# Attention steps on one core: the new sequence's projections first, and the last weighing one step later

## The chip, the cores and the metric

The kernel runs on one core of a Trainium2 chip, as one launch. Times are device microseconds (us) of that core, from the first instruction to the last.

## The reference

Six layers follow each other on x (16 sequences of 512 tokens, 128 channels): a feed-forward layer with LoRA experts, attention, the first layer again, a layer with gated experts, gated linear attention, and the experts again. The change is in the attention layer:

```python
qkv = jnp.einsum('bsi,oi->bso', x, W_qkv)          # x: layer norm of the input
Q, K, V = to_heads(split(qkv, 3))                  # 16 heads of 8
Q, K = apply_rope(Q), apply_rope(K)
scores = einsum('bhqd,bhkd->bhqk', Q, K) / sqrt(8)
attn = softmax(where(causal, scores, -inf), axis=-1)
out = einsum('bhqk,bhkd->bhqd', attn, V)
return einsum('bsi,oi->bso', out, W_o)             # added to the layer's input
```

## The kernel before

`attention_stage` (line 483) is written in raw Bass: each engine has a program of its own, in the order of the code, and semaphores join them. No scheduler moves anything. Each of the 16 sequences s is one **step**, and a step has 44 **units** j. A unit is one PSUM bank of scores (up to 128 x 512), for one head or for 2 or 4 heads of narrower tiles; units 0 to 21 are the first 8 heads, 22 to 43 the others.

In unit j TensorE makes two products (`products`, line 839, masks in line 848): the transposed scores of sequence s, which ScalarE turns into `probs` by an exponential (line 791), and the scores of sequence s+1, of which VectorE takes the row maxima (`row_max`, line 1043). TensorE can start unit j only when exponential j-2 is done, since the exponentials have two banks.

Between the units lies the rest of the work, at units that a table of numbers names (lines 514 to 517: E_ for TensorE, A_ for ScalarE, V_ for VectorE; work named j stands behind unit j, exponential j or row maximum j of that engine):

- **weigh(g)** (line 955): probs times values for four heads, g = 0 to 3, behind units 14, 24 and 36; group 3 stands behind the loop over the units, thus behind unit 43. It waits for the exponentials that it reads.
- **read_o / end_of** (lines 781, 768): ScalarE copies a group's result out of PSUM; **turn_o / turn_last_o** (969, 886): TensorE transposes it; **normalise** (1056, 1058): VectorE divides it.
- **turn_tokens, tokens_of, project_out, add_out** (894, 772, 900, 1067): the finished sequence is transposed, copied, projected and added to x.
- **moments, inverse_std, normalise_x, turn** (1013 to 1018, 684, 1023, 813): layer norm and transposition of sequence s+2; ScalarE copies the result to `xT` (741).
- **project(0), project(1), values** (823 and 824, 829): its query, key and value projections; VectorE's `rotate` (1033, 1035) reads the first two, ScalarE's `read_v` (745) the third. GpSimd's `split` (693 to 699) cuts queries and keys into three bf16 parts, SP's `write` and `stack` carry them through DRAM into the operands of the scores.
- **split_maxima, turn_maxima, read_maxima, maxima**: the row maxima are split on GpSimd (710 to 716), transposed on TensorE (879), copied by VectorE (1050) and put beside the queries by SP's DMA; half 0 is wanted at unit 0 of the next step, half 1 at unit 22.

One PSUM bank, `ps_a`, serves the turned x, the projections, the values, the turned maxima and the tokens; another, `ps_b`, the second half of the projections, the turned groups and the output projection.

## Time and profile before

| | us |
|---|---|
| median of 3 runs | 2614.56 |
| lowest and highest run | 2610.34, 2615.21 |
| the profiled execution | 2616.45 |
| span of its trace | 2614.7 |
| of it the attention stage's steps | about 198 to 980 |

The span is that of the instructions in the trace; the time of an execution is longer by what lies around them (here 1.75 us). TensorE is busy for 2112.2 us of the span, VectorE for 1906.7, ScalarE for 1430.8 and GpSimd for 1284.8, over stages with different limits. A timeline row gives a start, a duration, the engine and line, the tiles written and read, and in brackets how long the engine was idle before and what ended that. The granted clock is a share of TensorE's full 2.4 GHz.

### The profile page before, as it was taken

The numbers are of one execution on the slowest core, as the hardware profiler recorded it, in microseconds if no ns is written. First come the engines' busy times: TensorE is split into PE (matmuls) and PEld (weight loads), VectorE is DVE, ScalarE is ACT, GpSimd is POOL, SyncE is SP. The second block draws the span as 40 slices with busy tenths as digits, with TensorE's granted clock in tenths as the row PEclk, the third lists the DMA queues.
The fourth block names the chain that finished last, engine by engine and source line by source line (L and its number), as shares of the span: only waits on it lengthen the run. The fifth ranks groups of instructions, "written<-read, shape, count | busy, mean of one in ns | idle before, by whom it ended". The sixth has DMA issues, their size and how long they took to land. (4 is left out here: it accounts for less than half of the span.)

```text
span 2614.7 us, 50653 instructions
## 1 busy us (share of the span) xinstructions
PE 2112.2 (81%) x15620; PEld 1559.3 (60%) x15620; DVE 1906.7 (73%) x5089; ACT 1430.8 (55%) x2918; POOL 1284.8 (49%) x1209
## 2 busy tenths in 40 slices
PE   6668887887888876689979999298997899799990
PEld 5634444444444445567767887177776777678870
DVE  6676666666666666689867777288887898677775
ACT  4305555555555555577756666255453777566660
POOL 2242322322422424538874667377775388746661
PEclk8758999999999998889999999599999899999995
DMA  2021121121121124401135675110101011357657
GB/s 70 18 85 63 63 75 63 62 75 62 62 78 59 65 79 135 157 10 39 46 135 191 237 239 195 57 30 24 31 9 37 9 39 46 131 197 241 233 194 193
DMA packets 146722, 250.55 MB, mean 96 GB/s; under 512 B 20306, under 2 KB 100228, under 8 KB 136031
## 3 DMA queue, kind: packets, MB, share of 16 engines
q1 hardware_dynamic: 128350, 213.90, 24.7%
q0 software_dynamic: 18176, 34.14, 3.9%
q8 instruction: 111, 1.82, 0.3%
q14 instruction: 85, 0.69, 0.1%
HBM read 165.20 MB, written 85.63 MB: 96 GB/s over the span
## 5 line engine op out<-in xcount | busy, mean ns | idle before, releaser
L1043 DVE TENSOR_REDUCE attn_rowmax<-psum 128x1 f32<-128x512 f32 (+3 forms) x748 | 448.6, 635 | 237.7 <-PE psum L848 236.5
L791 ACT ACTIVATE attn_probs<-psum 128x512 f32<-128x512 f32 (+1 forms) x704 | 374.2, 562 | 389.0 <-PE psum L848 381.6
L839 PE MATMUL psum<-attn_qs,attn_ks 51*128 51x512 bf16 (+3 forms) x1024 | 256.1, 316 | 73.4 <-ACT attn_probs L791 68.1
L839 PE MATMUL psum<-attn_ks,attn_qs 48*128 48x512 bf16 (+3 forms) x1088 | 276.1, 324 | 7.5 <-DVE attn_rowmax L1043 5.6
L1361 POOL DMA_INDIRECT experts_answers<-ffn1a_y_rows,ffn1a_out_row x156 | 164.2, 1053 | 113.4 <-ACT ffn1a_y_rows L1431 73.5
L1361 POOL DMA_INDIRECT experts_answers<-ffn1b_y_rows,ffn1b_out_row x156 | 157.0, 1006 | 119.5 <-ACT ffn1b_y_rows L1431 81.7
L848 PE MATMUL psum<-attn_mask_qk 64*128 64x64 bf16 (+2 forms) x1496 | 195.4, 213 | 0.0
L839 PEld LDWEIGHTS psum<-attn_qs,attn_ks 51*128 51x128 bf16 x1024 | 82.5, 98 | 169.4 <-ACT attn_probs L791 101.2
L1729 DVE TENSOR_TENSOR ffn1a_hl<-ffn1a_h,ffn1a_hh 128x1024 fp32r<-128x1024 f32 x142 | 174.0, 1225 | 11.0 <-issue 0.4
L1729 DVE TENSOR_TENSOR ffn1b_hl<-ffn1b_h,ffn1b_hh 128x1024 fp32r<-128x1024 f32 x142 | 174.0, 1225 | 10.9 <-issue 0.4
L848 PE MATMUL psum<-attn_mask_kq 64*128 64x64 bf16 (+2 forms) x1408 | 181.2, 209 | 0.0
L1933 POOL TENSOR_TENSOR gla_state<-gla_state,gla_qT 128x512 f32<-128x512 f32 x128 | 160.8, 1277 | 41.5 <-DVE gla_state L2168 40.9
L1350 POOL DMA_INDIRECT experts_slots<-ffn1b_xs,ffn1b_rows x128 | 153.1, 1196 | 38.5 <-issue 38.5
L1350 POOL DMA_INDIRECT experts_slots<-ffn1a_xs,ffn1a_rows x128 | 152.1, 1188 | 38.3 <-issue 38.3
L955 PE MATMUL psum<-attn_probs,attn_v_aug 128*32 128x512 f32 (+3 forms) x2048 | 151.1, 436 | 13.4 <-ACT attn_probs L791 13.4
L848 PEld LDWEIGHTS psum<-attn_mask_qk 64*128 64x128 bf16 x1496 | 143.4, 101 | 25.2 <-issue 7.7
L2168 DVE TENSOR_TENSOR_SCAN gla_state<-psum,gla_pT 128x512 f32<-128x512 f32 x128 | 148.9, 1203 | 8.9 <-ACT gla_pT L1972 5.8
L693 POOL TENSOR_TENSOR attn_qparts<-attn_q_rot,attn_q_rot_sin 128x512 bf16<-128x512 f32 x18 | 22.8, 1269 | 264.4 <-DVE attn_q_rot_sin L1035 264.4
L848 PEld LDWEIGHTS psum<-attn_mask_kq 64*128 64x128 bf16 x1408 | 129.8, 99 | 35.5 <-issue 1.6
L2051 PEld LDWEIGHTS psum<-gla_w_orep,gla_state 128*128 128x128 f32 x1088 | 130.9, 194 | 13.4 <-issue 7.7
L2051 PE MATMUL psum<-gla_w_orep,gla_state 128*128 128x128 f32 x1088 | 134.1, 277 | 4.1 <-POOL gla_state L1933 4.1
L1727 DVE CAST ffn1b_hh<-ffn1b_h 128x1024 fp32r<-128x1024 f32 x142 | 100.3, 706 | 48.4 <-ACT ffn1b_h L1405 48.2
(424 smaller groups left out, 6292.4 us busy)
## 6 DMA issues: line engine op xcount, KB each, us to landing
ffn1a_w_ring<-experts_packed SPq DMA_DIRECT2D x39, 1026.5 KB, 5.1
ffn1b_w_ring<-experts_packed SPq DMA_DIRECT2D x39, 1026.5 KB, 5.1
attn_qs<-attn_spread SPq DMA_DIRECT2D x72, 192.0 KB
attn_ks<-attn_spread SPq DMA_DIRECT2D x72, 192.0 KB
ffn1a_x_in<-experts_slots SPq DMA_DIRECT2D x39, 264.0 KB, 4.9
ffn1b_x_in<-experts_slots SPq DMA_DIRECT2D x39, 264.0 KB
gla_answers<-experts_answers SPq DMA_DIRECT2D x32, 256.0 KB, 3.0
ffn1b_h<-experts_answers SPq DMA_DIRECT2D x16, 512.0 KB, 5.5
```

The lines of the kernel that those rows point to most:

```text
L791: act.activation(probs[:, j % RING, 0:n], ps_exp[j % 2][:, 0:n], ACT.Exp, scale=SCALE).then_inc(exp_ready, 1)
L839: last = pe.matmul(out[:, a * n:(a + 1) * n], stationary[k][r * ROWS:r * ROWS + rows, at, tile_of(w)], moving[k][r * ROWS:r * ROWS + rows, ...
L848: return pe.matmul(tile, table[rows, part, 0:P], along(table[rows, part, P:P + ROWS], 1, len(heads)), start=False, stop=(part == 1))
L955: last = pe.matmul(ps_o[32 * hh:32 * hh + 32, kt * P:N], v_aug[k][:, kt, 4 * g + hh, :], probs[:, l, at:at + n], start=(kt == 0), stop=(kt ...
L1043: dve.tensor_reduce(rowmax[:, NT - 1 - w, h:h + len(heads)], score_bank(n, j)[:, 0:len(heads) * width_of(w)].rearrange("p (a c) -> p a c", ...
L1350: pool.indirect_dma_start(out=ex.slots[:, :], out_offset=bass.IndirectOffsetOnAxis(ap=rows[:, g, k, at:at + 1], axis=0), in_=xs[:, r % XS_ ...
L1361: pool.indirect_dma_start(out=ex.answers[:, :], out_offset=bass.IndirectOffsetOnAxis(ap=out_row[:, j % OUT_RING, t:t + 1], axis=0), in_=y_ ...
L1727: dve.tensor_copy(hh[:, u % 2, cs, :], h[:, u % 2, cs, :])
L1729: dve.tensor_tensor(hl[:, u % 2, cs, :], h[:, u % 2, cs, :], hh[:, u % 2, cs, :].bitcast(F32), ALU.subtract).then_inc(split_ready, 1)
L1933: pool.tensor_tensor(state[k][:, v, :], state[k][:, v, :], qT[k][:, :], ALU.mult).then_inc(term_ready, 1)
L2051: last = pe.matmul(ps_o[:, t, :], state[1 - k][:, v, t * P:(t + 1) * P], w_orep[:, v, :] if v < DH else w_o[:, :], start=(v == 0), stop=(v ...
L2168: dve.tensor_tensor_scan(state[k][:, v, :], bank, pT[k][:, :], 0.0, ALU.add, ALU.mult).then_inc(dv_used, 1)
```

## The change

Three things, all in the attention stage:

- **The order in a step.** The new sequence's transposition and projections move from units 10 to 20 to units 3 to 12; the end of the sequence before (its last transposition, tokens and output projection) moves from units 3 to 8 to units 12 to 18, and the turned maxima of half 1 from unit 4 to unit 13. ScalarE's and VectorE's parts move with them. Moments are taken behind row maximum 0 rather than 1, and x is normalised behind 2 rather than 6.
- **The last weighing** of a sequence stands behind unit 1 of the next step, rather than behind unit 43 of its own.
- **Waits that follow from it.** `turn_maxima(1)` waits for `v_read` (the values are in its bank), `turn_last_o` for both rotations of the keys, and group 0's `turn_o` for the residual add. GpSimd takes the inverse deviation ahead of the split of the maxima, and SP writes the queries ahead of the maxima's DMA, and the first stack ahead of the maxima of the next sequence.

```diff
-    E_MAXIMA, E_LAST_O, E_TOKENS, E_OUT, E_TURN, E_Q, E_K, E_V, E_HALF = 4, 3, 6, 8, 10, 12, 16, 20, 29
-    A_TOKENS, A_TURN, A_V = 7, 11, 22
-    V_MAXIMA, V_LAST_O, V_NORM, V_OUT, V_Q, V_K, V_HALF_READ = 5, 4, 6, 9, 13, 17, 31
+    E_WEIGH, E_TURN, E_Q, E_K, E_V, E_LAST_O, E_MAXIMA, E_TOKENS, E_OUT, E_HALF = 1, 3, 5, 8, 12, 12, 13, 16, 18, 27
+    A_LAST_O, A_VALUES, A_TURN, A_V, A_TOKENS = 2, 6, 4, 13, 17
+    V_NORM, V_Q, V_K, V_LAST_O, V_MAXIMA, V_OUT, V_HALF_READ = 2, 6, 9, 13, 14, 19, 29
...
+                    write(0, k, s + 3)
                     maxima(1, k, s)
-                    write(0, k, s + 3)
                     write(1, k, s + 3)
+                    sp.wait_ge(exp_psum, s * UNITS + RING)
+                    stack(0, k, s + 3)
                     maxima(0, 1 - k, s + 1)
-                    for f in range(2):
-                        sp.wait_ge(exp_psum, s * UNITS + (f + 1) * UNITS // 2)
-                        stack(f, k, s + 3)
+                    sp.wait_ge(exp_psum, s * UNITS + UNITS)
+                    stack(1, k, s + 3)
...
+                    inverse_std(i * 2 + (k + 3))
                     split_maxima(1, i * 2 + k)
-                    inverse_std(i * 2 + (k + 3))
...
-                        if j == 0:
+                        if j == A_LAST_O:
                             end_of(s)
-                        if j == 2:
+                        if j == A_VALUES:
                             values(1 - k)
...
-                    pe.wait_ge(x_done, count)
+                    pe.wait_ge(x_done, count - (1 if count > 2 else 0))
...
             def turn_maxima(f, n):
+                if f == 1:
+                    pe.wait_ge(v_read, n + 3)
...
                 pe.wait_ge(o_read, s * 4 + 2)
+                if s < NB:
+                    pe.wait_ge(rope_read, (s + 3) * 4)
...
                     else:
-                        pe.wait_ge(rope_read, (s + 3) * 4)
+                        pe.wait_ge(x_done, s + 3)
...
+                    if j == E_WEIGH and s > 0:
+                        weigh(s - 1, GROUPS - 1)
...
-                weigh(GROUPS - 1)
+            weigh(NB - 1, GROUPS - 1)
...
-                        if j == 1:
+                        if j == 0:
                             moments((s + 2) * NT)
```

Behind the value projection TensorE has, in the kernel before, unit 21 (two narrow heads: L839 the two products, L848 the masks) and then the transposition of group 0:

```order
L829 MATMUL psum<-attn_w_v,attn_xT 128x128 [waits attn_rope_read]
L829 MATMUL psum<-attn_w_v,attn_xT 128x128 x3
L839 MATMUL psum<-attn_qs,attn_ks 128x256 [waits attn_exp_ready]
L839 MATMUL psum<-attn_qs,attn_ks 128x256
L839 MATMUL psum<-attn_ks,attn_qs 128x256 [waits attn_max_read]
L839 MATMUL psum<-attn_ks,attn_qs 128x256
L848 MATMUL psum<-attn_mask_kq 128x2x64
L848 MATMUL psum<-attn_mask_qk 128x2x64
L848 MATMUL psum<-attn_mask_kq 128x2x64
L848 MATMUL psum<-attn_mask_qk 128x2x64
L969 MATMUL psum<-ident,attn_oT 128x128 [waits attn_rope_read,attn_o_read]
L969 MATMUL psum<-ident,attn_oT 128x128 x3
```

In the changed kernel (where these lines are L830, L840, L849) the transposition of group 3 (L891) stands there, then unit 13, and then the turned maxima (L882) with the wait for the copied values:

```order
L830 MATMUL psum<-attn_w_v,attn_xT 128x128 [waits attn_rope_read]
L830 MATMUL psum<-attn_w_v,attn_xT 128x128 x3
L891 MATMUL psum<-ident,attn_oT 128x128 [waits attn_rope_read,attn_o_read]
L891 MATMUL psum<-ident,attn_oT 128x128 x3
L840 MATMUL psum<-attn_qs,attn_ks 128x512 [waits attn_exp_ready]
L840 MATMUL psum<-attn_ks,attn_qs 128x512 [waits attn_max_read]
L849 MATMUL psum<-attn_mask_kq 128x64
L849 MATMUL psum<-attn_mask_qk 128x64
L849 MATMUL psum<-attn_mask_kq 128x64
L849 MATMUL psum<-attn_mask_qk 128x64
L882 MATMUL psum<-attn_ident_b,attn_mparts 128x128 [waits attn_mparts_ready,attn_v_read]
L882 MATMUL psum<-attn_ident_b,attn_mparts 128x128 x3
```

The turned maxima stood behind unit 4 before, without that wait.

On VectorE, at the head of a step, this follows the moments before (L1043 row maxima, L1056 and L1058 the division of group 3; an ISA row only loads registers or waits):

```order
L1018 TENSOR_SCALAR attn_var_eps<-attn_mv 128x4
L1040 ISA
L1043 TENSOR_REDUCE attn_rowmax<-psum 128x1 [waits attn_score_psum]
L1040 ISA
L1043 TENSOR_REDUCE attn_rowmax<-psum 128x1 [waits attn_score_psum]
L1040 ISA
L1043 TENSOR_REDUCE attn_rowmax<-psum 128x1 [waits attn_score_psum]
L1055 ISA
L1056 RECIPROCAL attn_inv<-psum 128x16 [waits attn_oT_psum]
L1058 TENSOR_TENSOR attn_o_tok<-psum,attn_inv 128x4x32
L1040 ISA
L1043 TENSOR_REDUCE attn_rowmax<-psum 128x1 [waits attn_score_psum]
```

In the changed kernel (row maxima L1050, normalised x L1030):

```order
L1025 TENSOR_SCALAR attn_var_eps<-attn_mv 128x4
L1047 ISA
L1050 TENSOR_REDUCE attn_rowmax<-psum 128x1 [waits attn_score_psum]
L1047 ISA
L1050 TENSOR_REDUCE attn_rowmax<-psum 128x1 [waits attn_score_psum]
L1028 ISA
L1030 ISA [waits attn_rstd_ready]
L1030 REGISTER_ALU
L1030 TENSOR_SCALAR attn_xn<-x,attn_mv,attn_rstd 128x128
```

Two row maxima are left between the moments and the normalised x; group 3's division and the copy of the maxima have moved behind row maxima 13 and 14.

## Rows read from the trace of the kernel before

**Rows 1.** one step by busy time: PE, PEld, DVE, ACT, POOL, clock, DMA
```profile
541.00:590.00 49.00, 39.61 (x500) 22.30 (x499) 33.78 (x73) 26.84 (x53) 14.70 (x19) 0.97 0.21 68
```

**Rows 2.** timeline of ScalarE's line 768, once a step, the 2nd and 16th
```profile
248.53 0.59 ACT L768 ACTIVATE attn_oT<-psum 128x512 f32<-128x512 f32 x1
...
930.92 0.59 ACT L768 ACTIVATE attn_oT<-psum 128x512 f32<-128x512 f32 x1
```

**Rows 3.** TensorE's waits in one step: us in total, times, longest us
```profile
PE psum L839 <- ACT attn_probs L791: 4.3, 10, 0.5
PE psum L894 <- DVE attn_mT L1050: 1.5, 1, 1.5
...
PE psum L955 <- ACT attn_probs L791: 0.8, 1, 0.8
PE psum L900 <- ACT attn_o_tokT L772: 0.7, 1, 0.7
```

**Rows 4.** TensorE by microsecond: busy us (instructions), granted clock, DMA share, GB/s
```profile
546.00:547.00 1.00, 0.05 (x2) 1.00 0.01 4
551.00:552.00 1.00, 1.00 (x11) 0.50 0.00 0
573.00:574.00 1.00, 0.52 (x14) 1.00 0.16 54
```

**Rows 5.** TensorE's timeline: start us, duration us, line, out<-in, xcount [idle before]
```profile
540.85 0.39 PE L839 MATMUL psum<-attn_qs,attn_ks 51*128 51x512 bf16 x1
...
549.55 1.94 PE L900 MATMUL psum<-attn_w_o,attn_o_tokT 128*128 128x128 f32 x8 [0.73 <-ACT attn_o_tokT L772]
...
553.03 0.69 PE L813 MATMUL psum<-ident,attn_xn 128*128 128x128 f32 x4
...
555.44 1.12 PE L823 MATMUL psum<-attn_xT,attn_w_proj 128*128 128x512 f32 x2 [0.88 <-ACT attn_xT L741]
...
557.36 0.39 PE L839 MATMUL psum<-attn_qs,attn_ks 51*128 51x512 bf16 x1
...
565.56 1.16 PE L829 MATMUL psum<-attn_w_v,attn_xT 128*128 128x128 f32 x8 [0.87 <-DVE attn_k_rot_sin L1035]
...
567.68 0.39 PE L839 MATMUL psum<-attn_qs,attn_ks 51*128 51x512 bf16 x1
...
586.76 2.36 PE L955 MATMUL psum<-attn_probs,attn_v_aug 128*32 128x512 f32 x32 [0.83 <-ACT attn_probs L791]
589.05 0.39 PE L839 MATMUL psum<-attn_qs,attn_ks 51*128 51x512 bf16 x1
...
589.34 0.38 PE L839 MATMUL psum<-attn_ks,attn_qs 48*128 48x512 bf16 x1
```

**Rows 6.** ScalarE's timeline
```profile
568.76 0.59 ACT L745 ACTIVATE attn_v_new<-psum 128x512 f32<-128x512 f32 x1
...
585.62 1.08 ACT L791 ACTIVATE attn_probs<-psum 128x512 f32<-128x512 f32 x2 [0.54 <-PE psum L848]
```

**Rows 7.** VectorE's timeline
```profile
542.78 0.86 DVE L1013 BATCH_NORM_STATS2 attn_stats<-x 128x6 f32 x4
...
547.77 1.09 DVE L1023 TENSOR_SCALAR attn_xn<-x,attn_mv,attn_rstd 128x128 f32 x4
...
559.68 0.68 DVE L1035 TENSOR_TENSOR attn_q_rot_sin<-psum,attn_sin 128x512 f32<-128x512 f32 x1
...
587.18 0.29 DVE L1058 TENSOR_TENSOR attn_o_tok<-psum,attn_inv 128x128 f32<-128x128 f32 x1
```

**Rows 8.** GpSimd's timeline
```profile
544.41 1.02 POOL L684 TENSOR_TENSOR attn_rstd<-attn_var_eps,minus_half 128x4 f32<-128x4 f32 x1 [4.11 <-DVE attn_var_eps L1018]
560.54 1.27 POOL L693 TENSOR_TENSOR attn_qparts<-attn_q_rot,attn_q_rot_sin 128x512 bf16<-128x512 f32 x1 [15.11 <-DVE attn_q_rot_sin L1035]
...
565.58 1.16 POOL L699 TENSOR_TENSOR attn_qparts<-attn_q_rot,attn_qparts 128x512 bf16<-128x512 f32 x1
```

**Rows 9.** line 823: duration of one in ns, min/median/max, first and last start
```profile
L823 PE MATMUL psum<-attn_xT,attn_w_proj x72: 592/697/1222, 131.1 to 950.4; 128*128 128x512 f32 x72
```

More of the change, by code:

```diff
@@ L940, in exponent_mask, with weigh @@
                         last.then_inc(exp_psum, 1)
-                def weigh(g):
+                def weigh(s, g):
                     f, of = g // 2, g % 2
@@ L954, in weigh @@
                             l, at = fills[4 * of + hh]
-                            last = pe.matmul(ps_o[32 * hh:32 * hh + 32, kt * P:N], v_aug[k][:, kt, 4 * g + hh, :],
+                            last = pe.matmul(ps_o[32 * hh:32 * hh + 32, kt * P:N], v_aug[s % 2][:, kt, 4 * g + hh, :],
                                              probs[:, l, at:at + n], start=(kt == 0),
@@ L958, in weigh @@
                     last.then_inc(pv_done, 1)
-                weigh_at = {f * RING + G_END[of] + 2: 2 * f + of for f in range(2) for of in range(2)}
+                weigh_at = {f * RING + G_END[of] + 2: 2 * f + of for f in range(2) for of in range(2) if 2 * f + of < GROUPS - 1}
                 def turn_o(g):
@@ L979, in _ @@
                         score_mask(s + 1, j, part)
+                    if j == E_WEIGH and s > 0:
+                        weigh(s - 1, GROUPS - 1)
                     if j in weigh_at:
-                        weigh(weigh_at[j])
-                    if j == E_MAXIMA:
-                        turn_maxima(1, s)
-                    if j == E_LAST_O:
-                        turn_last_o(s)
-                    if j == E_TOKENS:
-                        turn_tokens(s)
-                    if j == E_OUT:
-                        project_out(s)
+                        weigh(s, weigh_at[j])
                     if j == E_TURN:
@@ L997, in _ @@
                         values(s + 3)
+                    if j == E_LAST_O:
+                        turn_last_o(s)
+                    if j == E_MAXIMA:
+                        turn_maxima(1, s)
+                    if j == E_TOKENS:
+                        turn_tokens(s)
+                    if j == E_OUT:
+                        project_out(s)
                     if j == E_HALF:
@@ L1094, in _ @@
                         row_max(s + 1, j)
-                        if j == 1:
+                        if j == 0:
                             moments((s + 2) * NT)
-                        if j == V_MAXIMA:
-                            read_maxima(1, s)
-                        if j == V_LAST_O:
-                            normalise(o_heads, channels_of(3), s * 4 + 2)
                         if j == V_NORM:
                             normalise_x((s + 2) * NT, s + 3)
-                        if j == V_OUT:
-                            add_out(s)
                         if j in (V_Q, V_Q + 1):
@@ L1108, in _ @@
                             rotate(1, s + 3, (j - V_K,))
+                        if j == V_LAST_O:
+                            normalise(o_heads, channels_of(3), s * 4 + 2)
+                        if j == V_MAXIMA:
+                            read_maxima(1, s)
+                        if j == V_OUT:
+                            add_out(s)
                         if j in V_O:
```

## The prediction

> **What bounds the kernel now.** The change touches the attention stage alone, so I read that stage alone. First, one step's busy times: in 49 us TensorE is busy for 39.61, VectorE for 33.78, ScalarE for 26.84 and GpSimd for 14.70 [rows 1]. No engine is full. Sixteen steps follow each other, and between the 2nd and the 16th the same ScalarE copy moves from 248.53 to 930.92 us, 48.74 us a step [rows 2]. Second, what TensorE waits for: ten times for an exponential (4.3 us together), once for the turned maxima (1.5 us), once before the last weighing for the exponential of unit 43 (0.8 us) [rows 3]. TensorE runs its program in order, so a step is its work plus its waits, and what has to be judged is where a wait ends. Third, its clock: 1.00 of the full level (2.4 GHz) nearly everywhere, but 0.50 (1.2 GHz) right behind the emptiest place of the step, where TensorE is busy for 0.05 us of a microsecond and the waits of 1.5 us (maxima) and 0.7 us (copied tokens) follow each other [rows 3, 4]. So a wait here can cost twice: its own length, and a slower clock for what follows.
>
> **The step that I walk through.** I take the step whose unit 0 starts at 540.85; the next unit 0 is at 589.05, 48.20 us later [rows 5]. Time t below is counted from the moment at which TensorE could start unit 0 if the weighing of group 3 did not stand ahead of it, which is when the exponential of unit 42 ends. The two last exponentials run from 585.62 to 586.70, so unit 42's ends near 586.16 [rows 6], and with 0.05 us for the signal t = 0 is 586.21, or 538.01 in the step shown. Unit 22 (the second half of the heads) starts at 567.68 [rows 5], t = 29.7. From unit 22 on, both programs do the same in the same order but for one 0.4 us transposition that moves by two units, so the comparison is: when does unit 22 start now?
>
> Of the 29.7 us the low clock has a part. The output projection with units 9 and 10 takes from 549.55 to 553.03, 3.5 us [rows 5]. At full clock the value projection, eight matmuls of the same shape, takes 1.16, and a unit 0.29 (from 589.05 to 589.34) [rows 5]; that makes 1.74, so the low clock costs 1.7 us, and unit 22 would start at t = 28.0 without it. The average step is 0.54 longer than this one, since in some steps the low clock lasts longer; 1.7 + 0.54 = 2.2 us is what the low clock now costs a step.
>
> **What the change removes.** (a) The weighing's wait for the exponential of unit 43. (b) The waits of units 2 and 3 for exponentials, up to 0.5 us each [rows 3], since the weighing (2.29 us, from 586.76 to 589.05 [rows 5]) now stands ahead of them and ScalarE catches up meanwhile. (c) The wait for the turned maxima: between their transposition (unit 13) and the tokens (unit 16) now stands a whole weighing.
>
> **What it adds, walked through at full clock.** Unit 0 starts at 0, unit 1 waits for exponential 43 and starts at 0.54, the weighing runs from 0.95 to 3.2, units 2 and 3 end at 3.9.
>
> The transposition of the new sequence waits for VectorE's normalised x. VectorE is still busy with group 2's normalisation, which ends at 587.47 (587.18 and 0.29 [rows 7]), t = 1.26. Then come row maximum 0, the moments (from 542.78 [rows 7] to GpSimd's start on them at 544.41 [rows 8], 1.5 us and the signal) and row maxima 1 and 2, in which GpSimd's inverse deviation (1.02 us) is hidden: 1.26 + 0.6 + 1.5 + 0.6 + 0.6 = 4.5, and the normalisation of 1.09 us [rows 7] ends at 5.6. TensorE **waits 1.8 us** from 3.9 to 5.7. In the kernel before, the moments came at unit 1 and the transposition at unit 10.
>
> Transposition, units 4 and 5: 6.85. Then the copy of xT behind exponential 4, as now: the query projection starts at 7.8 and, at 1.92 us (555.44 to 557.36 [rows 5]), ends at 9.7.
>
> The key projection needs both query rotations read. From the end of the query projection at 557.36 to the end of the second rotation at 560.36 [rows 5, 7] there are 3.0 us; here 2.7, since units 6 and 7 are 0.15 narrower each. Before, a weighing of 2.3 us filled that time. Now only units 6 to 8 do, which end at 11.0: it starts at 12.45, a **wait of 1.4 us**. It ends at 14.4. Units 9 to 12 end at 16.4, the key rotations at 17.25, and the value projection starts at 17.3, a wait of 0.9 as now.
>
> Value projection and group 3's transposition end at 19.1, unit 13 at 19.45. The transposition of the maxima shares its PSUM bank with the values and now waits for their copy. ScalarE does that behind exponential 13: 19.6 + 0.55 + 0.59 (568.76 [rows 6]) = 20.7, a **wait of 1.25 us**. With the maxima, unit 14 and weighing 0 it is 23.7; units 15, 16 and the tokens end at 24.95. The output projection starts at 26.75, since two ScalarE copies, group 0 and the tokens, now stand behind exponentials 16 and 17: a wait of 1.15 instead of 0.7. It ends at 27.9, and the units 19 to 21, with 0.45 us for exponential 19 and 0.3 for the residual add ahead of group 0's transposition, bring **unit 22 to t = 30.15**.
>
> So at full clock a step grows from 28.0 to 30.15 in its first half, +2.2 us: what (a) to (c) save is spent on four new waits.
>
> **Off the path.** GpSimd now takes the deviation ahead of the maxima, which the sum above counts. Its query split lasts 6.2 us (560.54 to 566.74 [rows 8]), from 12.45 to 18.7; SP's query write, three DMA issues, now stands ahead of the turned maxima, but begins 3.8 us before these are ready (22.5), so they are not held up and have some 7 us to land before unit 22 needs them. The key split ends at 24.9; the stacks are wanted a whole step later. I cost these at nothing. If the maxima landed late, unit 22 would wait by just that time.
>
> **The clock.** This is the term with no row of its own. The pauses ahead of the query projection (1.8 and 0.9 us, with 1.2 us of work between them) are longer than the two that bring 0.50 now (1.5 and 0.7), and the 1.4 us ahead of the key projection follow soon. Now the low clock falls on the output projection; then it falls on the projections. A projection matmul has taken up to 1222 ns against 592 [rows 9], so a projection of 1.92 us gains 1.9 at half clock. Lower bound: no fall, 0. Upper bound: query, key and value projections all at half clock, 1.9 + 1.9 + 1.1 = 4.9. I take the query projection whole and half of the key's, 1.9 + 1.0 = 2.9, nearer to the upper part because the pauses come one behind the other.
>
> The Trainium skill speaks against this change here: "TensorE: Matmul & The Clock Gate", section on psum-queue depth-cycling, says that frequent small idle gaps between groups of matmuls are enough to make the clock swing. In this trace the gaps of at most half a microsecond ahead of the units [rows 3] leave 1.00 in the second half of the step [rows 4], and the fall stands behind the longer ones. By that rule the low clock would hold over all the waits of the first half, which is the rival "long fall" below; by the rows alone, over the part that I took.
>
> **Sum.** Per step 2.2 + 2.9 - 2.2 = +2.9 us; over 16 steps +46. The profiled execution took 2616.45 us (span 2614.7), 1.9 above the median of the runs, so 2662 there and 2660 on the scale of the median.
>
> **Rivals.**
> *No fall.* The new pauses are spread out and the clock stays at 1.00: 2.2 - 2.2 = 0 per step, 2615 us, no measurable change. For it: no single pause of the walk is longer than 1.8 us. Against: the place that brings 0.50 now has no longer one.
> *Long fall.* Once low, the clock finds no full stretch until the weighing behind unit 14: 2.2 + 4.9 - 2.2 = +4.9 per step, 2693 us. For it: in the first 15 us each run of work is followed by a pause. Against: at half clock the work itself fills pauses.
> *Faster: the wait for x is hidden.* The 1.8 us exist only because TensorE is at the first transposition at t = 3.9 and VectorE at 5.6. If TensorE comes there later than 5.6 for a reason that I do not see, or VectorE begins its moments 1.8 us earlier, the largest pause goes, and with it the fall ahead of the query projection; with a half-slow key projection (1.0) left, 2.2 - 1.8 + 1.0 - 2.2 = -0.8 per step, 2602 us. For it: VectorE is busy for only 33.78 of 49 us [rows 1], so it has time to be ahead. Against: it too works in order, and in the new order unit 0 comes while group 2's normalisation is still due.
>
> **How the numbers follow.** Forecast 0.52, long fall 0.20, no fall 0.15, x hidden 0.13. Predicted: 2660. The walk itself may be off by 0.6 us a step, 10 us. For 8 in 10 the range takes in the forecast and reaches close to the two neighbours, 2618 to 2692. 0.2% is 5 us, about what a measurement of this kernel can tell from no change. Faster 0.15 (x hidden, and a sliver of no fall), within 0.2% 0.10, slower 0.75.
>
> **What would show it.** In the changed trace: TensorE's longest waits per step should be for attn_xn, for attn_q_rot_sin and for attn_v_new, at 1.8, 1.4 and 1.25 us; the wait for attn_mT and the weighing's wait for the exponential should be gone; 0.50 should lie on the query and key projections and no longer on the output projection; a step should take 51 to 52 us. I am wrong if the clock stays at 1.00 there, if units 2 and 3 still wait, or if one of the three waits is below half its size.

## The result, and the profile after

The changed kernel takes 2655.29 us (median of 4 runs, 2652.58 to 2662.69), the kernel before 2614.59 beside it: a ratio of 1.0161, interval 1.0140 to 1.0182. It is slower by 40.7 us; 2660 had been predicted. The profiled execution took 2652.58 us, its span is 2650.8.

One step of the changed kernel by busy time, with the columns of [rows 1]:

```profile
660.00:711.00 51.00, 40.04 (x488) 21.55 (x488) 33.37 (x71) 26.26 (x53) 14.69 (x19) 0.93 0.19 63
```

Against [rows 1] TensorE is busy for 0.43 us longer, the other engines for a little less; the clock is 0.93 in place of 0.97. One step differs from the next: over the 14 steps counted below TensorE's mean is 40.43 us against 39.68, and no other engine's differs by more than 0.25. ScalarE's copy that stands once in a step (L768 before, L769 now), the 2nd and the 16th:

```profile
249.34 0.59 ACT L769 ACTIVATE attn_oT<-psum 128x512 f32<-128x512 f32 x1
...
966.62 0.59 ACT L769 ACTIVATE attn_oT<-psum 128x512 f32<-128x512 f32 x1
```

A step takes (966.62 - 249.34) / 14 = 51.23 us against 48.74 [rows 2]. That is 2.49 more, 39.9 in 16 steps: the whole difference lies here. TensorE's waits over these 14 steps (us in total, times, longest), where [rows 3] has one step:

```profile
PE psum L840 <- ACT attn_probs L792: 49.8, 147, 0.5
PE psum L814 <- DVE attn_xn L1030: 27.1, 14, 2.1
PE psum L882 <- ACT attn_v_new L746: 16.4, 14, 1.2
PE psum L824 <- DVE attn_q_rot_sin L1042: 16.2, 14, 1.3
PE psum L905 <- ACT attn_o_tokT L773: 13.5, 14, 1.0
PE psum L830 <- DVE attn_k_rot_sin L1042: 11.6, 14, 0.9
PE psum L824 <- ACT attn_xT L742: 10.9, 14, 0.8
PE psum L974 <- DVE x L1074: 4.0, 14, 0.3
```

The list has no wait for `attn_mT` and none of the weighing (L960 now). The new ones are per step: normalised x 27.1 / 14 = 1.94, copied values 1.17, query rotations 1.16. The wait for the copied tokens grows to 0.96 from 0.7 [rows 3]. The steps come in two kinds by turns, one with 1.75 us for x, like the step below, and one with 2.12. TensorE by microsecond, with the columns of [rows 4]:

```profile
659.00:660.00 1.00, 0.05 (x4) 1.00 0.36 139
...
663.00:664.00 1.00, 1.00 (x2) 0.50 0.00 0
...
670.00:671.00 1.00, 1.00 (x2) 0.50 0.00 0
```

The emptiest microsecond is now the wait for x, and 0.50 lies on the query and the key projection. TensorE's timeline of the same step:

```profile
660.79 0.66 PE L814 MATMUL psum<-ident,attn_xn 128*128 128x128 f32 x4 [1.74 <-DVE attn_xn L1030]
...
662.84 2.08 PE L824 MATMUL psum<-attn_xT,attn_w_proj 128*128 128x512 f32 x2 [0.84 <-ACT attn_xT L742]
...
664.71 1.53 PE L825 MATMUL psum<-attn_xT,attn_w_proj 128*128 128x512 f32 x2
...
668.92 1.88 PE L824 MATMUL psum<-attn_xT,attn_w_proj 128*128 128x512 f32 x2 [1.25 <-DVE attn_q_rot_sin L1042]
...
670.60 1.91 PE L825 MATMUL psum<-attn_xT,attn_w_proj 128*128 128x512 f32 x2
...
675.59 1.16 PE L830 MATMUL psum<-attn_w_v,attn_xT 128*128 128x128 f32 x8 [0.92 <-DVE attn_k_rot_sin L1042]
...
684.63 1.16 PE L905 MATMUL psum<-attn_w_o,attn_o_tokT 128*128 128x128 f32 x8 [0.96 <-ACT attn_o_tokT L773]
```

The query projection takes 3.40 us (662.84 to 664.71 + 1.53) and the key projection 3.59, where one took 1.98, from start to end, at full clock in the kernel before (1.92 up to the start of the next unit [rows 5]); the value projection is at full clock (1.16), and the output projection is back at 1.16 from 1.94. In all 14 steps the query projection is slow (3.28 to 3.79 us); the key projection takes 3.00 to 3.78 us in ten of them and 1.98 in four.

### The profile page after: what moved, and what is told of

Same layout as the page of the kernel before. It is cut to its first block and busy times, and to the rows that moved or that the text cites. A ratio compares the mean times of both kernels' runs of the same rounds, so it can differ in the third digit from the quotient of the medians.

```text
span 2650.8 us, 50685 instructions
## 1 busy us (share of the span) xinstructions
PE 2114.7 (80%) x15620; PEld 1545.6 (58%) x15620; DVE 1908.6 (72%) x5089; ACT 1427.3 (54%) x2918; POOL 1306.1 (49%) x1209
## 5 line engine op out<-in xcount | busy, mean ns | idle before, releaser
L1050 DVE TENSOR_REDUCE attn_rowmax<-psum 128x1 f32<-128x512 f32 (+3 forms) x748 | 450.2, 637 | 274.6 <-PE psum L849 269.1
L840 PE MATMUL psum<-attn_qs,attn_ks 51*128 51x512 bf16 (+3 forms) x1024 | 254.0, 313 | 63.4 <-ACT attn_probs L792 57.5
L840 PE MATMUL psum<-attn_ks,attn_qs 48*128 48x512 bf16 (+3 forms) x1088 | 274.5, 321 | 6.9 <-DVE attn_rowmax L1050 5.7
L1368 POOL DMA_INDIRECT experts_answers<-ffn1a_y_rows,ffn1a_out_row x156 | 172.5, 1106 | 104.3 <-ACT ffn1a_y_rows L1438 62.5
L1368 POOL DMA_INDIRECT experts_answers<-ffn1b_y_rows,ffn1b_out_row x156 | 164.6, 1055 | 111.0 <-ACT ffn1b_y_rows L1438 71.1
L849 PE MATMUL psum<-attn_mask_qk 64*128 64x64 bf16 (+2 forms) x1496 | 192.3, 210 | 0.0
L840 PEld LDWEIGHTS psum<-attn_qs,attn_ks 51*128 51x128 bf16 x1024 | 80.0, 95 | 181.3 <-ACT attn_probs L792 103.7
L685 POOL TENSOR_TENSOR attn_rstd<-attn_var_eps,minus_half 128x4 f32<-128x4 f32 x18 | 18.3, 1018 | 334.9 <-DVE attn_var_eps L1025 334.9
L849 PE MATMUL psum<-attn_mask_kq 64*128 64x64 bf16 (+2 forms) x1408 | 177.7, 206 | 0.0
L849 PEld LDWEIGHTS psum<-attn_mask_qk 64*128 64x128 bf16 x1496 | 143.0, 101 | 20.9 <-issue 8.6
L849 PEld LDWEIGHTS psum<-attn_mask_kq 64*128 64x128 bf16 x1408 | 131.7, 98 | 38.4 <-issue 3.7
L960 PE MATMUL psum<-attn_probs,attn_v_aug 128*32 128x512 f32 (+3 forms) x2048 | 151.1, 436 | 0.8 <-ACT attn_probs L792 0.8
L1734 DVE CAST ffn1a_hh<-ffn1a_h 128x1024 fp32r<-128x1024 f32 x142 | 99.9, 704 | 46.8 <-ACT ffn1a_h L1412 46.8
```

Of the source, the lines that this page charges most:

```text
L840: last = pe.matmul(out[:, a * n:(a + 1) * n], stationary[k][r * ROWS:r * ROWS + rows, at, tile_of(w)], moving[k][r * ROWS:r * ROWS + rows, ...
L849: return pe.matmul(tile, table[rows, part, 0:P], along(table[rows, part, P:P + ROWS], 1, len(heads)), start=False, stop=(part == 1))
L960: last = pe.matmul(ps_o[32 * hh:32 * hh + 32, kt * P:N], v_aug[s % 2][:, kt, 4 * g + hh, :], probs[:, l, at:at + n], start=(kt == 0), stop ...
L1050: dve.tensor_reduce(rowmax[:, NT - 1 - w, h:h + len(heads)], score_bank(n, j)[:, 0:len(heads) * width_of(w)].rearrange("p (a c) -> p a c", ...
L1368: pool.indirect_dma_start(out=ex.answers[:, :], out_offset=bass.IndirectOffsetOnAxis(ap=out_row[:, j % OUT_RING, t:t + 1], axis=0), in_=y_ ...
L1734: dve.tensor_copy(hh[:, u % 2, cs, :], h[:, u % 2, cs, :])
```

## The experiments

Ratios are to the kernel before on the same chip. A "mean step" is the average over the 14 steps from the 2nd to the 16th copy in the one execution that was profiled. The kernel before took 2614.59 to 2620.36 us beside the runs, so mean steps of different runs can be off against each other by up to 0.4 us.

### How much is waiting, how much is clock

Useless matmuls on constants (`fill`, 384 columns each) stand in TensorE's longer pauses, once in the changed kernel and once in the one before. They write to PSUM banks that are free there, and change no result. With the clock at 1.00 (0.99 in the kernel before, where two steps still have a fall) the difference of the two is that of the waits alone.

```diff
+            def fill(bank, count):
+                for _ in range(count):
+                    pe.matmul(bank[:, 0:2 * (P + ROWS)].rearrange("p (a c) -> p a c", a=2), ident_b[:, :],
+                              mask_qk[:, :, :], start=True, stop=True)
...
                     if j == E_TURN:
+                        pe.wait_ge(mT_ready, s * 2 + 1)
+                        fill(ps_a, 9)
                         turn(s + 3)
                     if j == E_Q:
+                        pe.wait_ge(o_read, s * 4 + 2)
+                        fill(ps_o, 4)
                         project(0, s + 3)
```

In the changed kernel it is 9, 4, 7, 4, 6 and 5 of them ahead of the turn, the three projections, the maxima and the output projection:

> The changed kernel with useless bf16 matmuls (9, 4, 7, 4, 6, 5 of 384 columns) put into six of TensorE's waits: ahead of the transposition of x, the query, key and value projections, the turned maxima and the output projection. They write banks that are free there, and are sized a little below the waits. The length of the waits stays, the clock should not fall. Theory (the clock costs about 2.2 us a step in both kernels, the waits at full clock the rest): 35 us less than the changed kernel, 2620 us, steps of 49.0 us. If the clock were the whole of the loss and the waits nothing: below 2600. If the clock costs nothing, because the waits absorb it: 2655 or a little more.

In the kernel before, 8, 4, 4 and 4 ahead of the tokens, the output, the query and the value projection:

> The kernel before with useless matmuls of the same kind in four of its waits (8 ahead of the tokens, 4 ahead of the output, query and value projections). Theory: its clock costs 2.0 us a step too, so 33 us less, 2582 us, steps of 46.7 us; the difference to the filled changed kernel is then the waits alone, 2.3 us a step or 37 us. If the clock costs nothing: 2615 us or a little more.

Measured: 2612.61 us, ratio 0.9971 (0.9950 to 0.9992), for the changed kernel with fill; 2587.85, 0.9860 (0.9827 to 0.9893), for the kernel before with fill. The mean steps are 48.17 and 46.73. TensorE between 250 and 900 us of the changed kernel with fill, clock in the fourth column:

```profile
250.00:900.00 650.00, 585.26 (x7023) 1.00 0.20 68
```

So the waits alone cost 48.17 - 46.73 = 1.44 a step, the low clock costs the kernel before 48.74 - 46.73 = 2.0 and the changed one 51.23 - 48.17 = 3.06. Without the two steps that still fall (47.52 and 47.27) a step of the kernel before with fill takes 46.62 in the mean; by that the waits cost 1.55 and its clock 2.12. These two falls stand in the second half of a step, where nothing is filled, behind waits of half a microsecond for exponentials; the first begins on group 1's transposition, which takes 1.11 us where it takes 0.66 at full clock:

```profile
509.32 0.33 PE L839 MATMUL psum<-attn_qs,attn_ks 51*128 51x384 bf16 x1 [0.48 <-ACT attn_probs L791]
...
510.63 1.11 PE L974 MATMUL psum<-ident,attn_oT 128*128 128x128 f32 x4
```

A fill that lasts longer than its pause would make these steps too long. It does not: steps with a clock of 1.00 take 47.97 to 48.37 us in the run that fills one pause alone (below) and 47.98 to 48.38 here, and in the kernel before the output projection starts 2.03 us behind the tokens' transposition without fill and 2.02 with it.

ScalarE's timeline shows where in the step the 1.44 lie. The changed kernel with fill: exponentials 42 and 43, then 22 of the next step (first of three):

```profile
437.19 1.09 ACT L792 ACTIVATE attn_probs<-psum 128x512 f32<-128x512 f32 x2 [0.53 <-PE psum L849]
...
468.49 1.73 ACT L792 ACTIVATE attn_probs<-psum 128x512 f32<-128x512 f32 x3 [0.80 <-PE psum L849]
```

The same of the kernel before with fill:

```profile
474.37 1.09 ACT L791 ACTIVATE attn_probs<-psum 128x512 f32<-128x512 f32 x2 [0.54 <-PE psum L848]
...
503.60 0.60 ACT L791 ACTIVATE attn_probs<-psum 128x512 f32<-128x512 f32 x1 [0.47 <-PE psum L848]
```

From the end of exponential 43 to the start of exponential 22 it is 468.49 - 438.28 = 30.21 against 503.60 - 475.46 = 28.14: the first half grows by 2.07. In a step of the other kind, with the longer wait for x, it is 30.58, which makes 2.25 in the mean. That is more than the 1.44 to 1.55 of the whole step, so the rest must come back in the second half, and there it is. ScalarE copies a group behind exponential 26 and again behind 38; in the kernel before:

```profile
572.94 0.60 ACT L781 ACTIVATE attn_oT<-psum 128x512 f32<-128x512 f32 x1
...
583.12 0.60 ACT L781 ACTIVATE attn_oT<-psum 128x512 f32<-128x512 f32 x1
```

and in the changed kernel:

```profile
693.30 0.60 ACT L782 ACTIVATE attn_oT<-psum 128x512 f32<-128x512 f32 x1
...
702.82 0.60 ACT L782 ACTIVATE attn_oT<-psum 128x512 f32<-128x512 f32 x1
```

That is 10.18 against 9.52 us, 0.66 less. It is 9.52 in all 16 steps of the changed kernel, and 10.18 to 10.20 in 15 of the 16 before. TensorE's rows of that stretch name the cause. Before, units 25, 29, the transposition of half 0's maxima, unit 30 and the two products of unit 36:

```profile
571.59 0.39 PE L839 MATMUL psum<-attn_qs,attn_ks 51*128 51x512 bf16 x1
...
573.98 0.33 PE L839 MATMUL psum<-attn_qs,attn_ks 51*128 51x384 bf16 x1 [0.48 <-ACT attn_probs L791]
...
574.39 0.38 PE L879 MATMUL psum<-attn_ident_b,attn_mparts 128*128 128x128 bf16 x4
574.71 0.28 PE L839 MATMUL psum<-attn_qs,attn_ks 51*128 51x256 bf16 x1
...
578.72 0.39 PE L839 MATMUL psum<-attn_qs,attn_ks 51*128 51x512 bf16 x1
579.10 0.39 PE L839 MATMUL psum<-attn_ks,attn_qs 48*128 48x512 bf16 x1
```

Now, unit 25, the transposition, units 29 and 30, and unit 36:

```profile
691.95 0.39 PE L840 MATMUL psum<-attn_qs,attn_ks 51*128 51x512 bf16 x1
...
693.42 0.40 PE L882 MATMUL psum<-attn_ident_b,attn_mparts 128*128 128x128 bf16 x4
...
694.34 0.33 PE L840 MATMUL psum<-attn_qs,attn_ks 51*128 51x384 bf16 x1 [0.20 <-ACT attn_probs L792]
...
694.73 0.28 PE L840 MATMUL psum<-attn_qs,attn_ks 51*128 51x256 bf16 x1
...
698.74 0.39 PE L840 MATMUL psum<-attn_qs,attn_ks 51*128 51x512 bf16 x1
698.80 0.39 PE L840 MATMUL psum<-attn_ks,attn_qs 48*128 48x512 bf16 x1
```

The transposition, two units earlier, now fills part of a wait for an exponential (0.20 left of 0.48), so units 25 to 30 take 2.78 us instead of 3.12. And unit 36's second product, which needs a bank that VectorE has read, starts 0.06 instead of 0.38 behind the first: VectorE's copy of the maxima stands two units earlier too. The two make 0.34 + 0.32 = 0.66. This is read from the rows; no run moves that transposition alone. It fits with the other runs: the two copies lie 9.51 to 9.57 us apart in those with the transposition at unit 27, at least 10.17 in those with it at 29.

### Which of the parts costs

The order without the late weighing: the last weighing put back at the end of its own step.

```diff
-                    if j == E_WEIGH and s > 0:
-                        weigh(s - 1, GROUPS - 1)
...
-            weigh(NB - 1, GROUPS - 1)
+                weigh(s, GROUPS - 1)
```

> The changed kernel with the last weighing put back to the end of its own step; only the new order is left. Theory: unit 0 comes 2.3 us later against VectorE's chain of moments, so the wait for the normalised x grows from 1.9 to about 3 us and units 2 and 3 wait again; some 2 us a step more than the changed kernel, 2685 us. Rival (the moved weighing costs): below 2655, towards 2615 us.

Measured: 2706.67 us, 1.0312 (1.0253 to 1.0371), mean step 53.96. The row that explains it, TensorE's wait for x over the steps:

```profile
PE psum L814 <- DVE attn_xn L1028: 41.1, 13, 3.2
```

3.2 us a step instead of 1.94. Without the weighing in front, TensorE is at the turn still earlier, and x is no earlier. The weighing's wait for the exponential of unit 43 is back too, with 0.8 us. These two make 2.05 of the 2.73 us by which the mean step grows, and the granted clock between 250 and 900 us is 0.90 against 0.92; no run says whether that is the rest. The loss is larger than expected (2685). So the new order costs, and the moved weighing softens it.

The late weighing without the order: the kernel before with its last weighing at unit 1 of the next step, and the parts behind it moved no further than they must be.

```diff
-    E_MAXIMA, E_LAST_O, E_TOKENS, E_OUT, E_TURN, E_Q, E_K, E_V, E_HALF = 4, 3, 6, 8, 10, 12, 16, 20, 29
+    E_MAXIMA, E_LAST_O, E_TOKENS, E_OUT, E_TURN, E_Q, E_K, E_V, E_HALF = 4, 4, 6, 8, 10, 12, 16, 20, 29
+    E_WEIGH, A_LAST_O = 1, 2
```

> The kernel before with the last weighing alone moved to unit 1 of the next step (group 3's copy and transposition follow it by as little as they must: behind exponential 2 and unit 4). Theory (the loss is the new order's waits, the moved weighing is a gain): the wait for exponential 43 (0.8 us) and those of units 2 and 3 (0.5 each) go, the tokens start about 1.7 us earlier in a step; 16 steps give 28 us, so 2587 us, faster than before. Rival (the moved weighing itself is what costs, since it stands ahead of group 3's transposition and delays the tokens): 2620 to 2655 us, no faster than before.

Measured: 2638.62 us, 1.0079 (1.0056 to 1.0102), mean step 50.01. This expectation failed: slower, not faster. Two waits that stand in neither of the two kernels:

```profile
PE psum L840 <- DMA attn_ks<-attn_spread: 18.3, 14, 1.8
PE psum L895 <- DVE attn_o_tok L1061: 16.1, 14, 1.2
```

In the second, the transposition of the tokens waits 1.15 us for VectorE's division of group 3, where it waited 1.5 for the maxima: the weighing's new place makes the division late. In the first, unit 0 waits 1.3 us a step for the keys' stack, a DMA that SP issues behind that of the next sequence's maxima, 5.4 us ahead of unit 0 (340.12 and 345.54 us in one step). The weighing at the step's end had covered it; once moved, it no longer does. The changed kernel has the cure in its third part: SP issues the first stack ahead of those maxima. So that part was added to the run above:

```diff
                     write(1, k, s + 3)
+                    sp.wait_ge(exp_psum, s * UNITS + RING)
+                    stack(0, k, s + 3)
                     maxima(0, 1 - k, s + 1)
-                    for f in range(2):
-                        sp.wait_ge(exp_psum, s * UNITS + (f + 1) * UNITS // 2)
-                        stack(f, k, s + 3)
+                    sp.wait_ge(exp_psum, s * UNITS + UNITS)
+                    stack(1, k, s + 3)
```

> The kernel before with the last weighing at unit 1 of the next step, as in e1_weigh_only, and in addition SP's order of the changed kernel: the first stack as soon as unit 21 is done, ahead of the DMA of the next maxima. e1 took 2638.6 us, and its trace shows a wait of 1.3 us a step of unit 0 for the stack's DMA, which neither given kernel shows. Theory (the weighing at the end was the cover of that DMA, and SP's order takes its place in the changed kernel): the wait goes, 21 us less than e1, and the fall of the clock behind it gets rarer, another 5 to 20; 2595 to 2617 us, level with the kernel before or faster. Rival (the moved weighing costs by another way): 2635 us or more.

Measured: 2603.57 us, 0.9954 (0.9935 to 0.9972), mean step 47.77, and no DMA is waited for: the keys' stack is issued 9.6 us ahead of unit 0 (327.24 and 336.85). Late weighing and SP's order together gain 0.5%; the rest of the change, the order of the units with the waits that follow from it, loses it and more. The gain is held down by the clock: the wait for the division is still there, and behind it the clock falls in each of the 14 steps, for some 7 us over the tokens and the output projection (0.93 between 250 and 900 us, against 0.94 in the kernel before). With the pauses of both filled (below) it is larger, 45.2 us a step against 46.6.

### What the wait for x is worth

If the fall of the clock hangs on the wait for x, filling that pause alone must bring the clock back, though every other wait stays. Of the fills in the first diff only this one is left:

```diff
                     if j == E_TURN:
+                        pe.wait_ge(mT_ready, s * 2 + 1)
+                        fill(ps_a, 9)
                         turn(s + 3)
```

> The changed kernel with useless matmuls (9) in one wait alone, that of the first transposition for the normalised x. The wait keeps its length, all other waits stay as they are. In e6 the odd steps, without this wait, took 46.45 us with the clock at 1.00 throughout, against 51.2 in the changed kernel, although all other waits stood. Theory (the fall of the clock hangs on this one wait; its length costs 1.5 to 1.9 us a step, the clock behind it some 3): steps of about 48.2 us, as with all six waits filled, and 2608 to 2618 us. Rival (the fall belongs to the sum of the waits, and e6 escaped it for another reason): clock low again ahead of the key projection, steps above 50 us, 2640 us or more.

Measured: 2616.66 us, 0.9991 (0.9973 to 1.0009), mean step 48.48. Two of its steps:

```profile
298.54:346.91 48.37, 38.52 (x499) 1.00 0.20 68
346.91:394.89 47.98, 38.55 (x499) 1.00 0.20 68
```

The clock stays at 1.00 in 11 of the 14 steps, with the waits for the rotations (1.25 us), the values (1.17) and the tokens (0.96) all in place; in the other three it falls once, each time on the key projection, behind the wait for the query rotations.

Then the wait itself is taken away: VectorE takes the moments of the next x earlier, behind row maximum 36 of the step before, first for every second step (x in the odd steps is ready in time):

```diff
-                        if j == 0:
-                            moments((s + 2) * NT)
-                        if j == V_NORM:
+                        if k == 0 and j in (0, 36):
+                            moments((s + (2 if j == 0 else 3)) * NT)
+                        if j == V_NORM - k:
```

> The changed kernel, but in every second step (the odd ones) the moments are taken behind row maximum 36 of the step before, and x is normalised behind row maximum 1. Theory: in these 8 steps the wait of the first transposition for the normalised x (1.9 us) goes and nothing takes its place; 8 x 1.9 = 15 us, 2640 us, and odd steps about 1.9 us shorter than even ones (more, if the clock then stays up). Rival (the wait is absorbed, since the next wait, for the copy of xT or the query rotation, grows by as much): 2655 us and equal steps.

Measured: 2631.65 us, 1.0059 (1.0037 to 1.0082). An odd and an even step:

```profile
346.44:392.89 46.45, 36.83 (x488) 1.00 0.21 70
392.89:444.48 51.59, 40.43 (x491) 0.93 0.19 63
```

5 us lie between them, of which the wait is 2; the rest is clock (with the clock held by fill, a step with the longer wait for x takes 48.34). With the moments early in all steps (VectorE's last pass through the loop is written out for that, and x is normalised behind row maximum 1 rather than 2):

```diff
-                        if j == 0:
-                            moments((s + 2) * NT)
+                        if j == 36 and not (isinstance(s, int) and s == NB - 1):
+                            moments((s + 3) * NT)
```

> The changed kernel with the moments taken a step early, as in e6_moments_early, but in all steps (the loop of VectorE ends one body early and the last body is written out, without the moments that nobody needs). Theory: all steps like the odd steps of e6, 46.5 us with the clock at 1.00: 4.8 us less than in the changed kernel, 2655 - 16 x 4.8 = 2579 us, below the kernel before; the order itself is then no loss, the one wait for x is. Rival (odd steps only profited from what even steps lost, since even steps of e6 took 51.9): steps of 49 us, 2620 us.

Measured: 2597.33 us, 0.9904 (0.9874 to 0.9934), mean step 47.19, faster than before but 18 us behind the expectation. Two neighbouring steps:

```profile
389.94:436.38 46.44, 37.07 (x491) 1.00 0.21 70
436.38:483.94 47.56, 38.57 (x491) 0.96 0.20 69
```

7 of 14 steps take 46.4 us at 1.00, the others 47.6 to 48.1 with one fall. All seven falls begin on the key projection, behind its wait for the query rotations; the query projection is at full clock. Such a step (1.13 and 1.02 are full clock, 1.91 is not):

```profile
578.82 1.13 PE L824 MATMUL psum<-attn_xT,attn_w_proj 128*128 128x512 f32 x2 [0.47 <-ACT attn_xT L742]
579.78 1.02 PE L825 MATMUL psum<-attn_xT,attn_w_proj 128*128 128x512 f32 x2
...
583.47 1.57 PE L824 MATMUL psum<-attn_xT,attn_w_proj 128*128 128x512 f32 x2 [1.25 <-DVE attn_q_rot_sin L1042]
584.83 1.91 PE L825 MATMUL psum<-attn_xT,attn_w_proj 128*128 128x512 f32 x2
```

So the wait of 1.25 us for the query rotations can bring a fall too, only not in each step. No fall begins behind the waits for the values (1.17) and the tokens (0.96).

### The other new waits

The turned maxima behind the first weighing (unit 14 rather than 13), tokens, output and group 0's transposition two units later (the other engines' parts of these move with them), so that the copy of the values has time:

```diff
-    E_WEIGH, E_TURN, E_Q, E_K, E_V, E_LAST_O, E_MAXIMA, E_TOKENS, E_OUT, E_HALF = 1, 3, 5, 8, 12, 12, 13, 16, 18, 27
+    E_WEIGH, E_TURN, E_Q, E_K, E_V, E_LAST_O, E_MAXIMA, E_TOKENS, E_OUT, E_HALF = 1, 3, 5, 8, 12, 12, 14, 18, 20, 27
```

> The changed kernel with the turned maxima behind weighing 0 (unit 14) instead of unit 13, and the tokens, the output projection and group 0's transposition two units later. Theory: the wait for the copied values (1.2 us) is covered by the weighing; 19 us less, 2636 us, if the maxima's DMA still lands before unit 22 (it is then issued some 5 us ahead of it). If it lands late, a wait of unit 22 for attn_qs takes its place and the gain is gone: 2655 us or more.

Measured: 2624.04 us, 1.0022 (1.0005 to 1.0039), mean step 49.15. The wait for the values is gone, and that for the tokens goes from 0.96 to 0.61. The step is shorter by 51.23 - 49.15 = 2.08 us, more than these 1.17 + 0.35, and the clock between 250 and 900 us rises from 0.92 to 0.94. That is more than was expected (2636): the clock adds to it.

On top of the early moments in odd steps, their weighing moved to unit 7, with ScalarE's copy of the group and the spread of the values behind it, to cover the wait for the rotations:

```diff
-                    if j == E_WEIGH and s > 0:
+                    if j == E_WEIGH + 6 * k and s > 0:
```

> e6_moments_early, and in the odd steps the last weighing stands behind unit 7 instead of unit 1, ahead of the key projection. Theory: the key projection's wait for the query rotations (1.3 us) goes in these 8 steps, but units 0 to 3 stand together again and wait for exponentials (some 0.5 us each); 0 to 10 us less than e6, and no wait for attn_q_rot_sin in the odd steps. Rival (the projections are slow for the clock's sake alone): like e6.

Measured: 2628.32 us, 1.0036 (1.0018 to 1.0054), an interval that overlaps that of the run without it: in time this decides nothing. The wait for the rotations goes from 16.0 us over 14 steps to 8.5 over 7, but in the odd steps the wait for x comes back with about 1.2 us, since TensorE is at the turn a weighing earlier.

### What beats both

Early moments and late maxima together:

> e10_moments_all with the turned maxima behind weighing 0, as in e7_maxima_behind_weigh: neither the wait for x nor that for the copied values. Theory: 1.2 us a step less than e10, 45.3 us, 2560 us. If the wait for the values was only the cover of another (the tokens' or the output projection's), like e10.

Measured: 2577.67 us, 0.9831 (0.9804 to 0.9859), mean step 45.80: 18 us behind the expectation. 8 of 14 steps take 45.16 us at 1.00, as expected; the other six have one fall, again on the key projection.

The kernel before with late weighing and SP's order, and fill in its pauses (6, 2, 4 and 4 ahead of the tokens, the output, the query and the value projection):

> e5_weigh_and_sp (the order of the kernel before, with the last weighing at unit 1 of the next step and SP's new order) with useless matmuls in its waits (6 ahead of the tokens, 2 of the output, 4 of the query and value projections). Theory: e5's steps of 47.8 us hold some 2 us of low clock; 45.7 us a step, 2603 - 33 = 2571 us. Rival (the clock costs less where a step has fewer waits): 2585 us or more.

Measured: 2565.04 us, 0.9785 (0.9764 to 0.9807), mean step 45.30 with the clock at 1.00: the fastest of all, and it leaves the order of the units as it was. At a clock of 1.00 a step of it takes 45.2 us, the same as in the repaired new order above (45.16). What is left between the two is the clock; by these steps the new order as such is neither a loss nor a gain once its waits for x and for the values are gone.

## Why the prediction was right, and where it was not

**TensorE's program bounds the step.** The difference is 16 times that of a step, and the runs moved with TensorE's waits and its clock.

**What is removed, (a) to (c).** Neither the wait for the turned maxima nor the weighing's is in the list, and in the step shown units 2 and 3 no longer wait: TensorE is idle nowhere between the weighing and the turn of x but for x.

**The new waits.** Right in place and nearly in size: x 1.94 (1.8 predicted), query rotations 1.16 (1.4), values 1.17 (1.25), tokens 0.96 (1.15), residual 4.0 / 14 = 0.29 (0.3). The first half at full clock was walked from 28.0 to 30.15, from the end of exponential 42 to unit 22; with the clock held at 1.00 it measures, with both ends some half a microsecond later, 28.14 and 30.21, or 30.4 in the mean over both kinds of step.

**"From unit 22 on, both programs do the same in the same order but for one 0.4 us transposition that moves by two units, so the comparison is: when does unit 22 start now?"** This step failed. That one transposition is worth 0.66 us a step, some 11 us of the kernel: where it stood it came on top of the waits for exponentials, where it stands now it fills one, and VectorE's copy behind it no longer delays unit 36. An item that was named and given no price, which is why the waits cost 1.44 to 1.55 and not 2.2.

**The clock.** 2.9 was taken for the fall after, 3.06 measured; 2.2 for the fall before, 2.0 to 2.12 measured. The shares hold in the mean, not in each step. In the step shown the query projection loses 3.40 - 1.98 = 1.4 and the key projection 3.59 - 1.98 = 1.6. Over the 14 steps they lose 1.64 and 1.05, where 1.9 and 1.0 were taken; the 0.4 that is left of the 3.06 falls on the units and transpositions between. That the key projection came out at half was not reasoned, only chosen between two bounds, and the steps differ widely (0 to 1.8): here the number owes something to luck.

**Sum.** With the steps at 1.00 as the measure, 2.25 - 0.66 for the waits and 3.06 - 2.12 for the clock make 2.5 a step; measured 2.49, predicted 2.9. The forecast is too high by only 5 us because the second half's 0.66 is partly made up by the clock, which costs some 0.2 more than the 2.9 - 2.2 that were taken.

**Off the path at nothing.** In the changed kernel it holds: no DMA is among the waits. But "the stacks are wanted a whole step later" is wrong: SP issues the first stack of the keys at 689.13 us, 17 us ahead of the unit 0 that needs it (705.97), and in the kernel before 8 us ahead (580.85 and 589.05). There the weighing at the step's end had covered the first stack, and once it moves the stack is late by 1.3 us a step unless SP issues it earlier. That is shown in the order of the kernel before; no run has the changed kernel with SP's old order.

**The rivals.** *Long fall* did not come: the value projection runs at full clock in every step. With x's pause filled, gaps of up to 1.3 us left 1.00 in 11 of 14 steps; with early moments they brought a fall in 7 of 14; in the kernel before with fill only gaps of at most half a microsecond stood just ahead of the fall in 2 of 14. The Trainium skill's section on psum-queue depth-cycling ("TensorE: Matmul & The Clock Gate") tells of a kernel in which frequent small gaps between groups of matmuls were enough to make the clock swing. The runs agree in part: in those two steps such gaps seem enough, in the other twelve they were not. *No fall* is nearly what the run with one filled pause makes by hand, and its 2616.66 stands beside the 2615 that was given. *The wait for x is hidden* was priced at 2602 and at a step shorter by 0.8; built, by way of earlier moments, it is shorter by 48.74 - 47.19 = 1.55. The 0.66 of the second half is about as much as was missing.

## What to carry to other kernels

Work that stands at a boundary is also a cover: before it is moved, look for what lands beneath it (here a DMA, 1.3 us a step), and move that too. When work goes forward in one engine's order, move what feeds it on the other engines by as much: the projections came seven and eight units earlier, the moments one, and the wait for x with the clock behind it cost 51.23 - 47.19 = 4.0 us a step, more than all the rest gained. Price the smallest item that moves; 0.4 us of work may fill a wait or add to one.

## What the hardware showed beyond that

Useless work made kernels faster. Twenty fillers a step took the kernel before from 2618.55 to 2587.85 us: the clock went from 0.94 to 0.99, and TensorE had waited there anyway.

One pause decides for most of the rest. Filling the 1.94 us ahead of the turn alone brought a step from 51.23 to 48.48, 2.75 us for a pause that it does not shorten, while six other waits of 0.3 to 1.3 us stood.

With that pause filled or gone, every fall that is left begins on the key projection, behind 1.25 us for the query rotations: 3 of 14 steps with fill, 7 with early moments, 6 with late maxima as well. What stays open is why that wait brings a fall in one step and not in the next: with early moments the same waits, in the same order, gave 1.00 in one step and 0.96 in the next.
